# Rebuilding the 4-bit weights of a feed-forward stage on VectorE inside the loops of the two stages before it

## What was changed

The work on the 4-bit weights moves into a class, `Nf4`. Its data lie in the half of the weight buffer that attn0's weights leave free. It is cut into 32 pieces that VectorE runs in attn0, two in each step of its loop, and 25 that it runs at the ends of the steps of xattn0. Of the 45 pieces for thresholds, 23 lie in attn0 and 22 in xattn0. The masked tiles are now summed by VectorE in bf16 in place of TensorE in PSUM. The three stores and reloads through DRAM are issued in xattn0. What is left ahead of the loop of ffn0 is turning the first two weights and normalizing the first group. The diff is cut to its core; left out are the buffers, the signals and the small operations on the scales.

```diff
...
         def _(sp):
+            k.nf4.load(sp)
             after(sp)
+            k.nf4.exchange_scales(sp)
             for g in range(GROUPS):
+                if g == last_group:
+                    k.nf4.exchange_deq(sp)
                 for a, b in ((0, TG),) if g < last_group else ((0, TG // 2), (TG // 2, TG - 1), (TG - 1, TG)):
...
                 dve.wait_ge(*pv_psum(0, q + 1))
+                if q == k.nf4.SUM_AT:
+                    k.nf4.average(dve, V[0:NSB, SUM_COL:SUM_COL + 3])
                 pv = V[:, 0:AH * (AD + 1)].rearrange("p (h d) -> p h d", h=AH)
...
                     norm.vector(dve, g)
+                k.nf4.beside_attn0(dve, 2 * q)
                 if q + 1 < BATCH:
...
                 divide(q)
+                k.nf4.beside_attn0(dve, 2 * q + 1)
                 if q >= 1:
...
                     jobs.wait_freed(pe, ("v", g, 1))
+                if q == k.nf4.SUM_AT:
+                    k.nf4.sum_scales(pe, V[0:NSB, SUM_COL:SUM_COL + 3])
                 for h in range(AH):
...
                 sp.dma_start(ctxT[:, g % 2], xattn0_context(k)[g]).then_inc(ctx_loaded[g % 2].sem, 16)
+            for m in range(3):
+                k.nf4.exchange_weights(sp, m)
 
...
                     norm.vector(dve, g + 1)
+                k.nf4.beside_xattn0(dve, m)
             finish(BATCH - 1)
...
+class Nf4:
...
+    def load(self, sp):
+        for m in range(3):
+            sp.dma_start(self.raw[:, m].rearrange("p b n -> p (b n)"), self.sources[m]).then_inc(self.loaded.sem, 16)
...
+    def exchange_weights(self, sp, m):
+        N, full = len(cut(NF)), NF // P * P
+        sp.wait_ge(*self.quantized(0, m + 1))
+        sp.dma_start(self.weights_dram[m].rearrange("(p n) -> p n", p=P),
+                     self.scaled[:, m].rearrange("p b n -> p (b n)")).then_inc(self.stored.sem, 16)
+        sp.wait_ge(*self.stored(0, 16 * (m + 1)))
+        if m < 2:
+            sp.dma_start(self.rows[:, m, 0:N - 1, :],
+                         self.weights_dram[m, 0:full * D].rearrange("(f p n) -> p f n", p=P, n=D)).then_inc(self.reloaded[m].sem, 16)
+            sp.dma_start(self.rows[0:cut(NF)[-1], m, N - 1, :],
+                         self.weights_dram[m, full * D:NF * D].rearrange("(p n) -> p n", n=D)).then_inc(self.reloaded[m].sem, 16)
+        else:
+            sp.dma_start(self.rows3, self.weights_dram[2].rearrange("(r p n) -> p r n", p=P, n=NF)).then_inc(self.reloaded[m].sem, 16)
...
+    def scale(self, dve, m):
+        if m == 0:
+            dve.wait_ge(*self.loaded(0, 48))
+        dve.tensor_reduce(self.s1[:, m, :], self.raw[:, m], AX.X, ALU.max, apply_absolute_value=True).then_inc(self.scales_found.sem, 1)
...
+    def divide(self, dve, m):
+        dve.wait_ge(*self.scales_found(0, m + 1))
+        dve.reciprocal(self.rs1[:, m, :, 0], self.s1[:, m, :]).then_inc(self.inverted.sem, 1)
+        dve.wait_ge(*self.inverted(0, m + 1))
+        dve.tensor_tensor(self.scaled[:, m], self.raw[:, m], self.rs1[:, m].broadcast_to([P, PB, NB]),
+                          ALU.mult).then_inc(self.scaled_ready.sem, 1)
...
+    def level(self, dve, m, s):
+
+        total = self.raw[:, m]
+
+        def compare(j):
+            n = m * LEVELS + j
+            if j >= 3:
+                dve.wait_ge(*self.level_added(0, m * (LEVELS - 1) + j - 2))
+            dve.tensor_scalar(total if j == 0 else self.hit[:, j % 2], self.scaled[:, m], NF4_STEPS[j], NF4[j + 1] - NF4[j],
+                              ALU.is_gt, ALU.mult).then_inc(self.hit_ready.sem, 1)
+
+        if s == 0:
+            dve.wait_ge(*self.scaled_ready(0, m + 1))
+            if m > 0:
+                dve.wait_ge(*self.level_added(0, m * (LEVELS - 1)))
+            compare(0)
+            compare(1)
+            return
+        dve.wait_ge(*self.hit_ready(0, m * LEVELS + s + 1))
+        if s == 1:
+            dve.scalar_tensor_tensor(total, self.hit[:, 1], NF4[0], total, ALU.add, ALU.add).then_inc(self.level_added.sem, 1)
+        else:
+            dve.wait_ge(*self.level_added(0, m * (LEVELS - 1) + s - 1))
+            dve.tensor_tensor(total, total, self.hit[:, s % 2], ALU.add).then_inc(self.level_added.sem, 1)
+        if s + 1 < LEVELS:
+            compare(s + 1)
...
+    def weights(self, dve, m):
+        if m == 0:
+            dve.wait_ge(*self.deq_loaded(0, 16))
+        dve.wait_ge(*self.level_added(0, (m + 1) * (LEVELS - 1)))
+        dve.tensor_tensor(self.scaled[:, m], self.raw[:, m], self.deq[:, m].broadcast_to([P, PB, NB]),
+                          ALU.mult).then_inc(self.quantized.sem, 1)
...
+    def beside_attn0(self, dve, n):
+
+        if n < 6:
+            return self.divide(dve, n // 2) if n % 2 else self.scale(dve, n // 2)
+        if n == 13:
+            return self.partial(dve)
+        if n in (17, 18):
+            return self.requantize(dve, n - 17)
+        s = n - 6 - (n > 13) - 2 * (n > 18)
+        self.level(dve, s // LEVELS, s % LEVELS)
...
+    DONE = 32 - 6 - 3
...
+    def beside_xattn0(self, dve, n):
+
+        if n == 0:
+            return self.weights(dve, 0)
+        s = self.DONE + n - 1
+        if s < 2 * LEVELS:
+            return self.level(dve, 1, s - LEVELS)
+        if s == 2 * LEVELS:
+            return self.weights(dve, 1)
+        s -= 1
+        if s < 3 * LEVELS:
+            return self.level(dve, 2, s - 2 * LEVELS)
+        if s == 3 * LEVELS:
+            self.weights(dve, 2)
...
-    turn, copy = turn_weights(k, jobs, {0: reloaded[0](0, 32), KC: reloaded[1](0, 32)}, (6, 7))
+    turn, copy = turn_weights(k, jobs, {0: reloaded[0](0, 32), KC: reloaded[1](0, 32)}, (0, 1))
...
     def tensor(pe):
-        for m in range(3):
-            if m == 2:
-                pe.wait_ge(*quantized(0, 1))
-            for j in range(STEPS):
-                n = m * STEPS + j
-                if n == 12:
-                    norm.tensor(pe, 0)
-                if n == sum_at:
-                    pe.wait_ge(*part_ready(0, 1))
-                    pe.wait_ge(*norm.rest_ready(0, 2))
-                    pe.matmul(k.psum[7][0:NSB, 0:3], k.c["ones"][0:NSB, 0:NSB], part[:, :, 0], start=True,
-                              stop=True).then_inc(sum_psum.sem, 1)
-                pe.wait_ge(*hit_ready(0, n + 1))
-                for b in range(0, CODES, 512):
-                    at = slice(b, min(b + 512, CODES))
-                    last = pe.matmul(code_banks[m][:, at], k.identb[:, :], hit[:, n % HITS, at],
-                                     start=j == 0, stop=j == STEPS - 1)
-                last.then_inc(hit_summed.sem, 1)
-        pe.wait_ge(*quantized(0, 2))
-        turn(pe, True)
-        pe.wait_ge(*quantized(0, 3))
+        turn(pe)
+        norm.tensor(pe, 0)
 
     def tensor_step(pe, f):
...
     def vector(dve):
-        chain = Chain(dve, steps)
-        dve.wait_ge(*own)
-
-        def scale(m):
-            dve.tensor_reduce(s1[:, m, :], raw[:, m], AX.X, ALU.max, apply_absolute_value=True).then_inc(scales_found.sem, 1)
-            dve.wait_ge(*scales_found(0, m + 1))
-            chain(dve.reciprocal(rs1[:, m, :, 0], s1[:, m, :]))
-            dve.tensor_tensor(scaled[:, m], raw[:, m], rs1[:, m].broadcast_to([P, PB, NB]),
-                              ALU.mult).then_inc(scaled_ready.sem, 1)
...
-        def hits(m, a, b):
-            for j in range(a, b):
-                n = m * STEPS + j
-                if n >= HITS:
-                    dve.wait_ge(*hit_summed(0, n - HITS + 1))
-                dve.tensor_scalar(hit[:, n % HITS, :].rearrange("p (b n) -> p b n", b=PB), scaled[:, m],
...
-        scale(0)
-        hits(0, 0, HITS)
-        scale(1)
-        hits(0, HITS, 6)
-        scale(2)
-        norm.stats(dve, 0)
-        hits(0, 6, 10)
-        norm.normalize(dve, 0)
-        hits(0, 10, STEPS)
+        norm.vector(dve, 0)
         norm.split(dve, 0)
-        dve.wait_ge(*scales_loaded(0, 16))
-        dve.tensor_reduce(part[:, :, 0], s1b[:, :, :], AX.X, ALU.add).then_inc(part_ready.sem, 1)
...
-        hits(1, sum_at - STEPS + 2, 12)
-        weights(0)
-        hits(1, 12, STEPS)
-        hits(2, 0, 2 * HITS)
-        weights(1)
-        hits(2, 2 * HITS, STEPS)
-        weights(2)
 
```

More of the change, by code:

```diff
@@ L138, in __init__ @@
         self.psum = [self.ps[:, b, :] for b in range(8)]
-    SEM_BASE, SEM_HALF = 120, 68
+    SEM_BASE, SEM_HALF = 142, 57
     def start_phase(self, n):
@@ L276 @@
 QUADS = AH // 4
+SUM_COL = 384
 def attn16_weights(arena):
@@ L1241, with __init__, take, exchange_scales @@
 ROUND = 12582912.0
-HITS = 4
+LEVELS = len(NF4_STEPS)
+CODES = PB * NB
+class Nf4:
+    AT = 2048
+    SLOTS = BATCH * 2
+    SUM_AT = 7
+    def __init__(self, k, arena):
+        at = self.AT
+        def take(rows, cols, dt=F32):
+            nonlocal at
+            width = cols if dt == F32 else -(-cols // 2)
+            view = arena[0:rows, at:at + width]
+            at += width
+            return view if dt == F32 else view.bitcast(BF16)[:, 0:cols]
```

(126 more changed lines are left out.)

5 lines of the change are left out of this document (removed).

## What the kernel has to compute

```python
    blocks = flat.reshape(n_blocks, BLOCK_SIZE)
    scalers_1 = jnp.max(jnp.abs(blocks), axis=1)
    scaler_mean = scalers_1.mean()
    centered = scalers_1 - scaler_mean
    sb = centered.reshape(nsb, SCALER_BLOCK_SIZE)
    s_absmax = jnp.max(jnp.abs(sb), axis=1, keepdims=True)
    qf = 256.0 / (2.0 * s_absmax)
    q_scalers = jnp.clip(jnp.round(sb * qf), -128, 127).astype(jnp.int8).reshape(-1)
    scaled = (blocks / scalers_1[:, None]).reshape(-1)
    idx = jnp.argmin(jnp.abs(scaled[:, None] - NF4), axis=-1).astype(jnp.uint8)
...
    w1 = nf4_roundtrip(weight1)
    w2 = nf4_roundtrip(weight2)
    w3 = nf4_roundtrip(weight3)
    a = jnp.einsum('bsd,fd->bsf', x, w1)
    b = jnp.einsum('bsd,fd->bsf', x, w2)
    h = jax.nn.silu(a) * b
    return jnp.einsum('bsf,df->bsd', h, w3)
...
x = x + _L0_attn_ref(_layernorm(x, axis=-1), L0_attn_weight_qkv, L0_attn_weight_out)
x = x + _L0_xattn_ref(_layernorm(x, axis=-1), ctx_2048, L0_xattn_Wq, L0_xattn_Wk, L0_xattn_Wv)
x = x + _L0_ffn_ref(_layernorm(x, axis=-1), L0_ffn_weight1, L0_ffn_weight2, L0_ffn_weight3)
```

## Where the time went without the edit

| | before |
|---|---|
| time, median of 3 | 2368.29 us (2367.41 to 2369.7) |
| span of the profiled execution | 2366.1 us, 46893 instructions |
| busy PE / DVE / ACT / POOL over the span | 89% / 67% / 52% / 13% |
| 50 to 80 us (attn0), busy in 30 us: PE / DVE / ACT | 27.88 / 16.82 / 9.40 us |
| 190 to 220 us (xattn0), busy in 30 us: PE / DVE / ACT | 27.82 / 15.31 / 22.02 us |
| 300 to 350 us (start of ffn0), busy in 50 us: PE / DVE / ACT | 35.02 / 34.75 / 11.40 us |

### One profiled run, no edit

One profiled execution on the slowest core, in us unless ns is written; L12 is line 12 of the kernel. 1 busy time (PEld: TensorE's weight loads), 2 busy tenths in 40 slices (PEclk: granted clock), 3 DMA queues, 4 the chain that ended last, 5 costly groups with the idle time before them and its releaser, 6 DMA issues. The chain is left out here.

```text
span 2366.1 us, 46893 instructions
## 1 busy us (share of the span) xinstructions
PE 2105.4 (89%) x18948; PEld 1596.5 (67%) x18951; DVE 1576.1 (67%) x2945; ACT 1238.8 (52%) x2455; POOL 306.0 (13%) x309
## 2 busy tenths in 40 slices
PE   8979979989989898888888989979889879999996
PEld 5644437767745587666656666658656658999996
DVE  4443466666656798787857778867566676667663
ACT  3336724454456444555545466565478614656653
POOL 0010000011120000000010000000100114444442
PEclk9979989898999999899999999999989878999998
DMA  2020001100020000100020000010200025676663
GB/s 99 22 82 10 2 9 60 36 1 1 1 76 2 34 1 23 49 1 1 1 70 17 9 9 0 0 36 1 72 1 2 6 99 173 196 222 204 192 216 87
DMA packets 62649, 125.59 MB, mean 53 GB/s; under 512 B 16056, under 2 KB 45369, under 8 KB 62297
## 3 DMA queue, kind: packets, MB, share of 16 engines
q1 hardware_dynamic: 53626, 110.83, 13.9%
q0 software_dynamic: 8832, 12.06, 2.5%
HBM read 109.18 MB, written 15.80 MB: 53 GB/s over the span
## 5 line engine op out<-in xcount | busy, mean ns | idle before, releaser
L262 PE MATMUL ps<-ffn_xh,ffn_wh 128*128 128x256 f32 x644 | 183.9, 286 | 1.5 <-DVE ffn_xl L4258 1.5
L262 PE MATMUL ps<-ffn_xh,ffn_wl 128*128 128x256 f32 x644 | 182.3, 283 | 0.0
L262 PE MATMUL ps<-ffn_xl,ffn_wh 128*128 128x256 f32 x644 | 182.2, 283 | 0.0
L4253 DVE TENSOR_TENSOR ffn_wl<-ffn_fresh,ffn_wh 128x1792 fp32r<-128x1792 f32 x69 | 139.4, 2023 | 26.3 <-ACT ffn_wh L4133 26.2
L210 POOL TENSOR_TENSOR all_rstd<-all_mv,all_cst 128x4 f32<-128x4 f32 x41 | 9.6, 235 | 1048.3 <-DVE all_mv L193 1048.3
L1886 DVE SCALAR_TENSOR_TENSOR attn_xc<-attn_cx,all_w,attn_xc 128x512 f32<-128x512 f32 (+1 forms) x144 | 107.2, 749 | 49.8 <-ACT attn_xc L1737 46.1
L262 PEld LDWEIGHTS ps<-ffn_xh,ffn_wh 128*128 128x128 f32 x644 | 123.5, 192 | 1.7 <-DVE ffn_xl L4258 1.7
L4133 ACT ACTIVATE ffn_wh<-ffn_fresh 128x1792 fp32r<-128x1792 f32 x69 | 117.0, 1695 | 13.9 <-DMA ffn_fresh<-in_l3f_w 13.9
L262 PEld LDWEIGHTS ps<-ffn_xl,ffn_wh 128*128 128x128 f32 x644 | 123.4, 192 | 0.0
L262 PEld LDWEIGHTS ps<-ffn_xh,ffn_wl 128*128 128x128 f32 x644 | 123.3, 192 | 0.0
L2912 ACT ACTIVATE xattn_sc<-xattn_sc,xattn_mx 128x128 f32<-128x128 f32 x256 | 98.8, 392 | 17.7 <-DVE xattn_mx L3009 17.7
(11 more groups left out here) (483 smaller groups left out, 6110.1 us busy)
## 6 DMA issues: line engine op xcount, KB each, us to landing
ffn_fresh<-in_l3f_w SPq DMA_DIRECT2D x69, 896.0 KB, 4.8
all_w<-in_ctxT SPq DMA_DIRECT2D x12, 512.0 KB, 5.6
all_w<-in_ctx SPq DMA_DIRECT2D x8, 512.0 KB, 6.6
all_x<-in_x_rows SPq DMA_DIRECT2D x4, 512.0 KB, 7.8
all_x<-x_seq SPq DMA_DIRECT2D x4, 512.0 KB, 5.3
all_w<-in_l2x_o SPq DMA_DIRECT2D x1, 2048.0 KB, 9.3
all_w<-in_l2f_up SPq DMA_DIRECT2D x1, 2048.0 KB, 7.7
xattn_ctxT<-in_ctxT SPq DMA_DIRECT2D x4, 512.0 KB, 3.6
```

The costliest lines, as they stand in the source:

```text
L262: last = pe.matmul(out, a, b, start=start and n == 0, stop=stop and n == 2)
L4253: dve.tensor_tensor(wl[:, j % 2, piece(q)], fresh[:, piece(q)], wh[:, j % 2, piece(q)].bitcast(F32), ALU.subtract).then_inc(low_ready.sem, 1)
```

## Forecast, written ahead of the run

TensorE waits for VectorE at the third stage's start, while TensorE bounds the two stages taking the work. About 43 us go and 14 come back, 29 us net: 2368.3 falls to 2339 us, range 2329 to 2352.

## On the chip

Change in run time: -1.3%.

The changed kernel took 2341.64 us, median of 4 (2335.28 to 2342.29), against 2368.99 us, median of 4, of the kernel before in the same comparison: a ratio of 0.9873, 95% interval 0.986 to 0.9887. A second comparison on another occasion gave 2340.15 us and 0.9872 (0.9854 to 0.9889). The forecast was 2339 us, with 2329 to 2352 as its range.

What follows compares the result with a forecast made beforehand.

Steps and rivals of the forecast that it cites:

- 7.5 us of normalization: Start of the third stage: normalization took 10.5 us with some 3 us of threshold work inside, by itself about 7.5 us.
- The sum of what comes back: VectorE work moved into the first two stages, which TensorE bounds: together about 14 us come back, against 43 us gone.
- The price of a piece: VectorE, both stages: a compare of 0.52 us and a bf16 add of about 0.88 us, a piece about 1.45 us.
- two pieces fit into VectorE's waits in a step with projections: First stage: VectorE idles 1.64 us ahead of the transpose and about as long ahead of the residual add; two pieces just fit.
- The last four steps of the first stage: Only 0.69 us idle; VectorE needs about 3.2 + 2.9 us and waits, against steps of some 4.7 us: costs 6 to 8 us.
- The first steps: The two steps that also normalize a group are already long on VectorE: 4 us for them and the larger scale pieces.
- The second stage: One piece per step of about 5 us, VectorE half idle, but TensorE waits for scaled queries at each group: 2 to 3 us.
- The strongest way to the other side: Pieces delay transposes in all 48 steps of both stages by nearly 1.45 us, some 70 against 43, near 2395 us; slower 0.03.

## Review

### Why the prediction was right

The main cause of the measured 27 us is that the first product of the feed-forward stage no longer waits for the rebuilding of the weights, on which VectorE was busy for most of the time ahead of it: from the last residual add of the stage before to the first product it was 51.6 us and is 7.8 us. The prediction put this at 43 us by taking 7.5 us of normalization, with the turning of the weights beside it, out of 51; it measured 43.8. The normalization takes 7.0 us by itself, though the compares inside it had been 4.3 us and not some 3: part of them lay in VectorE's waits. That it is the place and not the new way of summing was shown by running all the new work at the old place, which took 2400.66 us, 30 us more than the kernel before. The other half, the old sums on TensorE moved into the loops, was not run, so what the new way of summing costs there is not known.

The sum of what comes back was right in size, 14 us forecast and 15.2 us in the profile (9.3 in the first stage, 5.9 in the second). A kernel with no such work in the loops, which also leaves out the 4-bit rounding and takes the weights as they are, took 2322.47 us, 0.70% of the time below the changed one. Against its profile the two stages are 6.4 and 5.0 us longer: its first stage was itself 3.0 us longer than in the kernel before, at a lower granted clock. So up to 3 of the 9.3 us may be the clock's and not the pieces'. The terms of the sum, against the kernel before, were less good than the sum:

- The price of a piece held: 1.45 us forecast; a compare of 0.521 and an add of 0.884 us were measured, with about 0.08 us of overlap between most neighbours. That two pieces fit into VectorE's waits in a step with projections held as well: the six steps from the fifth tile to the eleventh cost 0.4 us in all.
- The last four steps of the first stage were forecast to cost 6 to 8 us and cost 2.2. VectorE is indeed without a wait in the middle ones, 5.34 us from add to add, but the durations of its operations cannot be added up, since they overlap (5.9 us of them in 5.3), and of the four steps only the first had been as short as forecast (4.6 us and then 5.1 to 5.2, where 4.7 was taken). That first one, which holds a piece of 1.6 us, took 1.8 of the 2.2 us.
- The first steps, with the 1.6 us pieces and a normalization, cost 6.7 us up to the fifth tile, where 4 were forecast. With the first step left free, and all pieces moved into VectorE's waits, the first tile's add came 3.4 us earlier.
- The second stage cost 5.9 us and not 2 to 3, and for another reason than the one given. TensorE's waits for the scaled queries stayed as they were, 7.5 us in all. What grew was the wait for the normalized rows, at two steps, from 0.5 to 1.7 us, and with it came a stretch at half clock (granted clock 0.79 over 8 us, 1.00 without pieces). Without pieces in this stage, and with the weights unrounded, the two jumps of 2.75 and 2.65 us by which the loop had fallen behind were gone, and the kernel took 2331.61 us.
- The prediction had no term for what lies behind the first product. There 3.0 us more were lost in the profile, 1.3 us of it in the feed-forward stage, whose first products ran at the lower clock (0.53 over the 11 us in which they start, 0.84 in the kernel before), and 1.7 us later. That low clock is not the pieces' doing: in the kernel without any it was 0.56 over the same 11 us of the stage. The later part moves from one execution to the next: two profiles of the changed kernel ended 2.3 us apart, 1.5 us of it behind the last add of the second stage.

One term was 5 us too large and two were 3 us too small, which nearly cancels; that the sum came within 1.2 us, and the median within 3 us of the forecast, is partly luck, the more so as 3 us are within what the same work takes more or less from one profile to another. The strongest way to the other side, pieces that delay every step of both stages, did not occur: in the second stage the loop is delayed at two of 32 steps.

### What to carry to other kernels

Work that one engine does alone ahead of a stage is well moved into the loops before it, even in a dearer form, if in each step it fits into that engine's wait; look for the waits step by step, since the busy share of a stage hides that the steps with a normalization, the first and most of the last have little or none. Price it by the steps that have no wait, from start to start of the rows and not from their durations. Then look at the other engines in the chosen gap: the widest gap here, between the stages, was under GpSimd's memsets.

### What the runs showed of the hardware that was not expected

- A compare of 128x1408 bf16 on VectorE took 2.97 and 3.21 us in place of 0.52 when it began under a GpSimd memset of 3.51 and 3.56 us, and ended just after it. A bf16 add of two tensors beside the same memsets took 0.89 us, as elsewhere. The other way round, a GpSimd operation on 4 columns took 0.75 us beside a compare and an add, and 1.49 us beside a 1.6 us operation with two tensor inputs, against 0.20 us alone.
- A wait of TensorE of 1.7 us in a loop that is otherwise busy, 1.2 us longer than without the pieces, was followed by a stretch at 1.2 GHz (granted clock 0.79 over 8 us), and the step came 2.7 us later. A wait of 1.2 us in the same place (1.18 and 1.19 us in two kernels) was followed by such a stretch in one of them and by none in the other (0.79 and 1.00).
- Neighbouring operations on VectorE overlap by 0.07 to 0.09 us in the rows, except where the second needs what the first has just made: there it starts 0.03 to 0.04 us after the end.
- Half-clock stretches in the later stages differ between kernels that are the same there, and between executions of one kernel. From the first product of the feed-forward stage to the end, two kernels with the same work there took 1996.4 and 2008.7 us. With them single times of one kernel spread over 3 to 15 us, and differences of 2 to 3 us could be read from rows but not from the times.
